# Copies, a scaling and the final sums of the last two elements on VectorE, in another order

**Profiler page.** One profiled execution on the slowest core, in us unless ns is written; L12 is line 12 of the kernel. 1 busy time (PEld: TensorE's weight loads), 2 busy tenths in 40 slices (PEclk: granted clock), 3 DMA queues, 4 the chain that ended last, 5 costly groups with the idle time before them and its releaser, 6 DMA issues.

```text
span 446.6 us, 16723 instructions
## 1 busy us (share of the span) xinstructions
PE 413.0 (92%) x6147; PEld 312.6 (70%) x6147; DVE 370.2 (83%) x1220; ACT 378.0 (85%) x1483; POOL 252.9 (57%) x371
## 2 busy tenths in 40 slices
PE   7999999998789997999999999999999999998761
PEld 5645656655457676877888788887878888887650
DVE  5699999989858895497787999888889988989844
ACT  1799999998955556599999999999999999999961
POOL 4197888878867661014345346554554654465765
PEclk9899999999969999999999999999999999999996
DMA  7242000000000001998775678567566857753000
GB/s 209 60 145 80 9 14 11 6 13 5 11 1 2 0 2 24 261 219 203 152 175 127 151 151 197 131 153 162 126 156 152 188 120 160 181 146 78 6 7 24
DMA packets 54391, 44.87 MB, mean 100 GB/s; under 512 B 43952, under 2 KB 49328, under 8 KB 54320
## 3 DMA queue, kind: packets, MB, share of 16 engines
q1 hardware_dynamic: 53616, 43.59, 41.4%
q10 hardware_dynamic: 704, 0.32, 0.3%
HBM read 22.92 MB, written 20.97 MB: 98 GB/s over the span
## 4 chain that ended last, share of the span: by engine, by line
PE 73%; DVE 12%; ACT 8%; POOL 3%; issue 2%; DMA 1%; SPq 1%; POOLq 0%; ACTq 0%; DVEq 0%
PE PS L1003 63%; PE PS L1213 4%; ACT prob L525 3%; PE PS L1019 3%; PE PS L1179 1%; DMA wr<-in_wr 1%; DVE nmax L707 1%; DVE nmax L709 1%; DVE relr L755 1%; POOL prob L322 1%; DVE relw L750 1%; DVE nmax L678 1%; DVE probT L685 1%; PE PS L1169 1%; DVE nmax L772 1%
## 5 line engine op out<-in xcount | busy, mean ns | idle before, releaser
L379 POOL TENSOR_TENSOR prob<-prob,rsum 128x480 f32<-128x480 f32 x64 | 66.4, 1057 | 86.2 <-DVE rsum L905 60.7
L525 ACT ACTIVATE prob<-prob,nmax 128x120 f32<-128x120 f32 x256 | 100.5, 425 | 0.0
L441 ACT ACTIVATE prob<-PS,nmax 128x120 f32<-128x120 f32 x256 | 89.6, 394 | 4.3 <-DVE nmax L772 2.5
L322 POOL TENSOR_TENSOR prob<-prob,rsum 128x480 f32<-128x480 f32 x64 | 62.5, 988 | 25.2 <-DVE rsum L745 12.7
L441 ACT ACTIVATION_READ_ACCUMULATOR prob<-PS,nmax 128x1 f32 x256 | 61.6, 240 | 0.0
L525 ACT ACTIVATION_READ_ACCUMULATOR prob<-prob,nmax 128x1 f32 x256 | 59.1, 231 | 0.0
L1003 PE MATMUL PS<-xnT,wq 128*128 128x128 f32 x288 | 43.4, 287 | 2.2 <-ACT xnT L593 1.1
L1003 PE MATMUL PS<-ctx,wk 128*128 128x120 f32 x288 | 41.3, 280 | 0.0
L1003 PE MATMUL PS<-rT,qv 64*32 64x152 f32 x2048 | 40.8, 292 | 0.3 <-DVE qu L873 0.3
L1003 PE MATMUL PS<-probT,hv 120*64 120x128 f32 x512 | 35.0, 279 | 6.2 <-ACT probT L610 4.4
L1003 PEld LDWEIGHTS PS<-probT,hv 120*64 120x64 f32 x512 | 27.3, 136 | 18.4 <-ACT probT L610 8.5
(11 more groups left out here) (191 smaller groups left out, 1073.7 us busy)
## 6 DMA issues: line engine op xcount, KB each, us to landing
rel_scratch<-relw SPq DMA_DIRECT2D x128, 152.0 KB, 2.6
relr<-rel_scratch SPq DMA_DIRECT2D x64, 240.0 KB, 4.6
ctx<-in_ctxT SPq DMA_DIRECT2D x32, 60.0 KB, 1.9
out_x<-fin SPq DMA_DIRECT2D x16, 64.0 KB, 3.8
x_all<-in_x SPq DMA_DIRECT2D x1, 640.0 KB, 7.4
wr<-in_wr SPq DMA_DIRECT2D x1, 512.0 KB, 5.8
wq<-in_wq SPq DMA_DIRECT2D x1, 512.0 KB, 3.8
wk<-in_wk SPq DMA_DIRECT2D x1, 512.0 KB, 4.6
```

The source lines that it names most:

```text
L322: return pool.tensor_tensor(pr, pr, cols(rsum[p], g, HG).unsqueeze(2).to_broadcast([S, HG, SK]), ALU.mult)
L379: return pool.tensor_tensor(pr, pr, cols(rsum[p], g, HG).unsqueeze(2).to_broadcast([S, HG, SK]), ALU.mult)
L441: last = act.activation(cols(prob[p], n, SK), cols(scores, q, SK), ACT.Exp, bias=nmax[p][:, n:n + 1], accum_out=ssum[p][:, n:n + 1])
L525: last = act.activation(cols(pr, n, SK), cols(pr, n, SK), ACT.Exp, bias=bias[:, n:n + 1], accum_out=total[:, n:n + 1])
```

**Old kernel.**

| | before |
|---|---|
| median of 3 runs | 446.26 us (445.74 to 450.49) |
| profiled execution | 448.59 us, span of its profile 446.6 us |
| busy share of the span | PE 92%, ACT 85%, DVE 83%, POOL 57% |
| window 420 to 435 us, busy of 15 us | PE 10.64, ACT 10.65, DVE 7.60, POOL 10.43 |
| window 435 to 447 us, busy of 12 us | PE 1.94, ACT 2.20, DVE 4.87, POOL 6.40 |

**Computes.**

```python
# layer 1 attention: 16 heads of 64, 128 queries, 120 keys, relative positions
attn = softmax(where(mask, -INF, (content + shifted_relative + biases) / sqrt(128)))
out = einsum('bijn,bjdn->bidn', attn, hv) * sigmoid(q @ head_w)
out = layernorm(out.reshape(b, 128, 1024) @ Wo + q) * ln_g + ln_b
x = x + out
# layer 1 product in int8
lhs = layernorm(x)
q_lhs = clip(round(lhs / lhs_scale), -127, 127)      # lhs_scale: absmax of a row / 127
acc = q_lhs @ q_rhs
x = x + acc * lhs_scale * rhs_scale
```

**Patch.** For the last two elements, 14 and 15, DVE does some work that ACT and POOL did: the second copy of products of element 14, one of each pair of `probT` copies of element 15, the scaling of one group of heads of element 15, and the final scale and sum of both. In step 18 DVE's order is then: copy, quantisation, residual, denominators, `probT` copy, scaling. PE gets two more waits for copies that are now made by two engines.

```diff
+        def finished_by_vector(t):
+            return isinstance(t, int) and t >= NB - 2
...
                     scale_probs(p, 3).then_inc(A1["scaled3"], 1)                  # POOL
-                    scale_probs(p, 2).then_inc(A1["scaled2"], 1)
+                    if not at_step(t, NB - 1):
+                        scale_probs(p, 2).then_inc(A1["scaled2"], 1)
                 t, p = s - 7, 1 - par
-                if on(t):
+                if on(t) and not finished_by_vector(t):
...
-                    act.wait_ge(A1["av"], 4 * t + 4)                              # ACT
-                    act.activation(cols(oT1, 1, 512), PS[:, 7, :], ACT.Copy).then_inc(A1["oT1"], 1)
+                    if not at_step(t, NB - 2):
+                        act.wait_ge(A1["av"], 4 * t + 4)
+                        act.activation(cols(oT1, 1, 512), PS[:, 7, :], ACT.Copy).then_inc(A1["oT1"], 1)
...
-                    act.activation(query_half(probT, 0), heads(PS[0:SK, 5, :], 2 * HG), ACT.Copy)\
-                        .then_inc(A1["probT0"], 1)
+                    if not at_step(t, NB - 1):
+                        act.activation(query_half(probT, 0), heads(PS[0:SK, 5, :], 2 * HG), ACT.Copy)\
+                            .then_inc(A1["probT0"], 1)
...                                                                                # probT2 likewise
+                if at_step(s, NB + 2):                                            # DVE
+                    t, p = NB - 2, par
+                    dve.wait_ge(A1["av"], 4 * t + 4)
+                    dve.wait_ge(A1["y_ps"], t)
+                    dve.tensor_copy(cols(oT1, 1, 512), PS[:, 7, :]).then_inc(A1["oT1"], 1)
+                    quantise()
+                    residual()
+                    denominators()
+                    t, p = NB - 1, 1 - par
+                    dve.wait_ge(A1["probT_ps"], 2 * t + 1)
+                    dve.wait_ge(A1["av"], 4 * t)
+                    dve.tensor_copy(query_half(probT, 0), heads(PS[0:SK, 5, :], 2 * HG)).then_inc(A1["probT0"], 1)
+                    dve.wait_ge(A1["rsum"], 2 * t + 2)
+                    pr = heads(cols(prob[p], 2, HG * SK), HG)
+                    dve.tensor_tensor(pr, pr, cols(rsum[p], 2, HG).unsqueeze(2).to_broadcast([S, HG, SK]), ALU.mult)\
+                       .then_inc(A1["scaled2"], 1)
+                else:
+                    denominators()
+                    quantise()
...
+                if not at_step(s, NB + 2):
+                    residual()
+                for t, p in ((NB - 2, 1 - par), (NB - 1, 1 - par)):
+                    if at_step(s, t + 7):
+                        dve.wait_ge(F1["acc_ps"], t + 1)
+                        dve.wait_ge(F1[f"stored{p}"], loads(t - 2, p))
+                        dve.scalar_tensor_tensor(out=fin[p][:, :], in0=PS[:, 3, 384:384 + D], scalar=tiny[p][:, 2:3],
+                                                 in1=rhs_scale[:, :], op0=ALU.mult, op1=ALU.mult).then_inc(F1["deq"], 1)
+                        dve.wait_ge(F1["deq"], t + 1)
+                        between()
+                        dve.tensor_tensor(fin[p][:, :], row(x_all, t), fin[p][:, :], ALU.add).then_inc(F1["out"], 1)
...                                                                                # after the statistics of element 14
+                if at_step(s, NB + 2):
+                    t = NB - 1
+                    dve.wait_ge(A1["probT_ps"], 2 * t + 2)
+                    dve.wait_ge(A1["av"], 4 * t + 2)
+                    dve.tensor_copy(query_half(probT, 0), heads(PS[0:SK, 4, :], 2 * HG)).then_inc(A1["probT2"], 1)
...
                     pe.wait_ge(A1["probT2"], t + 1)                               # PE
+                    if at_step(t, NB - 1):
+                        pe.wait_ge(A1["probT3"], NB)
...                                                                                # probT0 and probT1 likewise
```

More of the change, by code:

```diff
@@ L632, in layer1 @@
                         .then_inc(A1["probT3"], 1)
-                    act.activation(query_half(probT, 0), heads(PS[0:SK, 4, :], 2 * HG), ACT.Copy)\
-                        .then_inc(A1["probT2"], 1)
+                    if not at_step(t, NB - 1):
+                        act.activation(query_half(probT, 0), heads(PS[0:SK, 4, :], 2 * HG), ACT.Copy)\
+                            .then_inc(A1["probT2"], 1)
                 t, p = s - 2, par
@@ L898, in layer1 @@
                                              op0=ALU.add, op1=ALU.min).then_inc(A1["masked"], 1)
[L899 to L911, removed]
+                def denominators():
+                    t, p = s - 3, 1 - par
+                    if on(t):
+                        dve.wait_ge(A1["probs"], 4 * t + 4)
+                        dve.scalar_tensor_tensor(out=cols(rsum[p], 1, 2 * HG), in0=cols(ez[p], 1, 2 * HG), scalar=1.0,
+                                                 in1=cols(ssum[p], 1, 2 * HG), op0=ALU.add, op1=ALU.mult).then_inc(A1["fden"], 1)
+                        dve.wait_ge(A1["fden"], 2 * t + 2)
+                        dve.reciprocal(cols(rsum[p], 1, 2 * HG), cols(rsum[p], 1, 2 * HG)).then_inc(A1["rsum"], 1)
@@ new lines, in quantise, with residual @@
+                def quantise():
+                    t, p = s - 6, par
+                    if on(t):
+                        dve.wait_ge(F1["inv"], t + 1)
+                        dve.tensor_scalar(xf[p][:, :], xf[p][:, :], tiny[p][:, 1:2], 127.0, ALU.mult, ALU.min).then_inc(F1["clip"], 1)
+                        dve.wait_ge(F1["clip"], t + 1)
+                        dve.tensor_scalar(qx[p][:, :], xf[p][:, :], -127.0, MAGIC, ALU.max, ALU.add).then_inc(F1["q"], 1)
+                def residual():
+                    t, p = s - 4, par
+                    if on(t):
+                        dve.wait_ge(A1["y_ps"], t + 1)
+                        dve.tensor_tensor(uo[p][:, :], PS[:, 2, 0:D], row(xn_all, t), ALU.add).then_inc(A1["u"], 1)
@@ L1355, in layer1 @@
                     pe.wait_ge(A1["probT0"], t + 1)
+                    if at_step(t, NB - 1):
+                        pe.wait_ge(A1["probT1"], NB)
                     for q in range(HG):
```

**Forecast.** The prediction took the drain, the last steps with no new element entering, to be ordered by ACT. Gains of 1.8 us before element 15's residual and 0.9 at the end, 2.7 off 446.26, gave 443.6 us, range 442.6 to 445.0.

**After the run.** Change in run time: -0.61%.

| | before | after |
|---|---|---|
| median | 446.57 us (444.95 to 451.85, 20 runs) | 444.31 us (441.69 to 448.97, 20 runs) |
| ratio after / before | | 0.9939, 95% interval 0.9919 to 0.9959 |
| profiled execution | 448.59 us, span 446.6 us | 446.94 us, span 445.1 us |

The kernel is 0.6% faster: 0.0061 x 446.57 = 2.7 us by the ratio, 2.26 us by the medians. Every ratio here leaves out the runs that took over 1.5% longer than the fastest of their kernel; two of these, one of the filled change further down and one of the kernel before in the same session, took 995.7 and 993.18 us. The two profiled spans differ by 1.5 us only. The runs of one kernel spread by several microseconds with the mean clock granted to PE over the span: of the 20 runs of the change, the three at 0.987 took 441.69 to 442.50 us, the three at 0.975 and 0.976 took 444.95 to 447.13 us.

What follows compares the result with a forecast made beforehand.

Steps and rivals of the forecast that it cites:

- first term: Element 14's second product copy, on DVE at about 424.0: output projection follows without a gap, about 1.0 us earlier.
- Probability copies: Element 15's transposed probabilities: DVE and ACT copy halves side by side in two pairs, counted 0.8 us of 1.0.
- The scaling on DVE: Element 15's scaling on DVE keeps the second pair from waiting for POOL; no size of its own.
- Final sums: Last output: two DVE passes, near 0.7 us, replace 1.57 us on ACT and POOL, saving 0.9 us.
- The chain between: Normalisation behind element 15's residual: untouched, it moves earlier with the residual by about 1.8 us.
- The way to slower: DVE holds denominators behind the residual, stretches copies beside POOL's scaling; both pairs end about 1 us later, some 448 us.

Runs made afterwards that it cites:

- the filled change: The change with 13 extra products of constants put into PE's waits in steps 16 to 19; ratio 0.9934 (0.9903 to 0.9964) against the kernel before.

**Why the prediction was right, and where one step was not.**

**The time.** The forecast was 443.6 us, from three gains of 1.0, 0.8 and 0.9 us in the drain; measured were 444.31 us, a ratio of 0.9939 (0.9919 to 0.9959). The main cause of the gain is that the drain's chain is shorter: by 0.73 us where DVE and ACT share the copies of element 15's transposed probabilities, by 0.90 us at the final sums, and, at full clock only, by 1.22 us at the product copy of element 14. From the start of element 14's second products to the end of the last sum the drain took 22.25 us before. With the change and the clock at 1.00 from those products to element 15's first transposes (in a kernel whose PE waits were filled with idle products) it took 19.48 us; in two traces of the change as it is, with PE at 0.50 of its clock for most of that stretch, 20.49 and 21.07 us. So the drain is 1.18 to 2.77 us shorter, and the whole time 2.7 us by the ratio.

That the sum was met does not confirm its first term. Without the product copy the drain was 1.64 us shorter in the trace, and yet that kernel measured 2.8 us faster (0.9937, 0.9913 to 0.9961); the times do not tell whether the first gain is in them, and part of the agreement may be luck.

**Product copy, the step that failed: "about 1.0 us earlier".** The prediction had the second half of element 14's projection follow the older work in PE's queue with no gap once DVE makes the copy, and so start 1.0 us earlier. The gap of 1.01 us did go. The gain came at full clock alone, and then a little larger: with this copy alone on DVE the stretch from element 14's second products to element 15's first transposes took 3.62 us, against 4.84, a gain of 1.22. In both traces of the change as it is the granted clock was 0.50 (1.2 GHz) for most of that stretch, and it took 4.71 and 5.29 us, a gain of 0.13 and a loss of 0.45. Before the change ACT's late copy ordered this stretch; the early copy puts PE itself on the path, the second products and the first half of the projection ahead of it, and in the first of these traces they took 1.98 + 1.87 us at the low clock instead of 1.09 + 1.16. The prediction read PE's 1.01 us of idle time as free to be won and did not ask at which clock PE would do the work. How often this stretch meets the low clock is open. The times hint that it is often: in one session the change without this copy measured 0.9937 and the whole change 0.9969 (0.9941 to 0.9996), no faster.

The Trainium skill, in "TensorE: Matmul & The Clock Gate", Part 1, says that the array's clock is gated by how busy PE has been, at either half or full rate. The traces agree in the two levels, 0.50 and 1.00 of the clock, and in that both falls came behind a wait of PE, of 1.79 and 1.78 us. They do not show that this wait by itself brings the clock down: four kernels with the same wait kept 1.00.

**Probability copies, 0.8 us: the mechanism and the size hold, the reason for the deduction does not.** The prediction let ACT and DVE make the two copies of each pair side by side, worth 0.50 us a pair, and took 0.2 off the 1.0 because DVE would do the residual and the denominators first. From element 15's first transposes to its residual 7.97 us became 7.24, 0.73 less, in both traces of the change. The two pairs gave 0.40 us each (1.14 us from the start of the copies to the products became 0.74) and 0.07 us went elsewhere. DVE's residual and denominators ended at 427.99 in the first trace, and both copies started at 428.02, so nothing was lost to them. What is missing is that a pair now lasts as long as DVE's copy, 0.69 us, where ACT's first copy took 0.60: that takes 0.1 off the 0.50.

**The scaling on DVE.** The prediction said that it keeps the second pair from waiting for POOL. It does: with the product copy moved and the scaling left on POOL, the second transposes waited and the 7.97 us became 8.29; with the whole change at full clock (PE's waits filled) they were 7.32.

**Final sums, 0.9 us: right.** DVE was to do in two passes what ACT and POOL did. From the last quantisation to the end of the last sum 3.12 us became 2.22 in the first trace of the change, and 2.23 with only the final sums moved to DVE. The two DVE passes took 0.35 and 0.29 us.

**The chain between, left untouched: right.** From element 15's residual to its quantisation it is 6.31 to 6.32 us in all eight traces.

**The way to slower**, the denominators held behind the residual and DVE's copies stretched beside POOL's scaling, did not come. The denominators did run behind the residual, but the first pair of copies started 0.03 us after them; with only the final sums moved and this order kept, the stretch to element 15's residual grew by 0.09 us. DVE's copies took 0.69 us, in the first pair beside POOL's scaling and in the second not, and the kernel's other DVE copy of nearly this size 0.66 on average. What was stretched is DVE's scaling, 0.95 us, and no wait for it shows in the products and transposes behind the copies.

The time of a whole run could not have shown these parts. The kernel with only the product copy moved measured 1.0004 (0.9972 to 1.0035), with only the final sums moved 1.0007 (0.9977 to 1.0037), while the drain was 0.92 and 0.80 us shorter in their traces; the runs of the kernel as changed spread from 441.69 to 448.97 us with the clock.

**What to carry to other kernels.**

Taking a late engine off the path pays only down to the next wait, and here that was PE itself: before an idle gap of PE is counted as gain, ask what the work around the gap costs at the low clock, here 1.98 + 1.87 us instead of 1.09 + 1.16. When two engines share copies that one did in turn, the gain is the second copy less what the slower engine adds, 0.40 us of 0.50 here. For gains of 1 us in a run that spreads by several, mark fixed events in the trace and compare the stretches between them.

**Unexpected on the hardware.**

- Executions with the same work before step 18 met two clocks. From element 14's second products to element 15's first transposes the granted clock was 1.00 in four of the six traces without extra products on PE, and 0.50 for most of that time in the other two, both of the whole change. The fall began before the changed instructions; whether their placement has a part in it was not tried. Low stretches come and go in unchanged parts as well: from 12 to 16 us the granted clock was 0.58 to 0.71 in four of all eight traces and 1.00 in the other four, among them the two with the low clock in the drain.
- Some DVE work with all its inputs in SBUF was stretched beside POOL, DVE copies out of PSUM were not. Beside POOL's scaling the second quantisation pass took 0.89 us (with only the product copy moved), and 0.23 us where that scaling had ended (425.83 us in the kernel after). The DVE scaling, which has two SBUF inputs, ran beside POOL's scaling and its next pass and took 0.95 us; another DVE pass over 128x480 with two SBUF inputs took 0.64 us while POOL was idle (415.21 us in the kernel after). The product copy out of PSUM took 0.69 us beside POOL's scaling, and a DVE maximum over 128x480 in SBUF 0.64 us. POOL was stretched as well: its next pass over `fin` took 0.87 us beside DVE's scaling, in the row below, and 0.46 us without it. The Trainium skill, "SBUF — State Buffer", section "Who interferes with whom", says that a DVE instruction with two SBUF inputs contends with a GpSimd instruction that reads SBUF, and one with at most one SBUF input outside the two-port modes does not; the trace agrees, with 0.95 and 0.69 us.

The row, of the kernel after:

```profile
429.02 0.87 POOL L397 TENSOR_TENSOR fin<-fin,rhs_scale 128x128 f32<-128x128 f32 x1
```
